# Attention with two heads in TensorE's row halves, and ten of sixteen token tiles projected during attention

## The diff under test

Q and K of two heads stand one above the other, each with three products of parts (48 rows, 50 with the maxima) in its half of the 128 partitions; the fourth product, low by low, is gone. Scores and maxima of a pair of heads are issued one after the other in the two halves. The three banks of maxima are one tensor; a pair of cells that starts at the first bank is one operation, and one instruction of VectorE reduces both. The causal mask of the maxima is added by two matmuls for a cell of four diagonal blocks. `project` does six token tiles, and VectorE measures the mean and the deviation of the other ten, whose statistics and the split weights go through DRAM. In each of the first ten groups one tile is projected: nine side cells take turns in the ring of banks, ScalarE reads them, and GpSimd normalises, splits and adds the bias of V. GpSimd also splits the row maxima, and ScalarE copies their transposes. The diff, cut (`ALONE` and `ASIDE_TOO` are the lists of cells, operations and their plan without and with side cells):

```diff
+SOON = 6
+ASIDE = TILES - SOON
...
+            def measure(e):
+                dve.wait_ge(xe_landed[e % 2], 16 * (e // 2 + 1))
+                for j in range(BLOCKS):
+                    dve.bn_stats(stats_e[:, e * BLOCKS + j, :], x_e[e % 2][:, j, :]).then_inc(measured, 1)
...
+            for t in range(SOON):
+                tile(t, t % 2, t + 1 < SOON)
...
+HALF = P // 2
+PAIRS_G = G // 2
+KMAX = 3 * HD
+KSCORE = KMAX + 2
+Q_STACK, K_STACK = (0, 0, 1), (0, 1, 0)
...
+def tile_cells(j):
+    cells = [("diag", j, j, [(h, i, i, 1) for i in ORDER]) for h in range(G)]
+    for a in range(2):
+        two = [(h, 2, 0, 2) for h in (a, a + 2)]
+        cells += [("two", j, j, [x]) for x in two] if (j, a) == (0, 1) else [("two", j, j, two)]
+    cells += [("three", j, j, [(h, 3, 0, 2) for h in (a, a + 2)]) for a in range(2)]
+    cells += [("ends", j, j, [(a, 1, 0, 1), (a + 2, 1, 0, 1), (a, 3, 2, 1), (a + 2, 3, 2, 1)]) for a in range(2)]
+    for c in reversed(range(j)):
+        cells += [("chunk", j, c, [(h, i, 0, BLOCKS)]) for i in ORDER for h in range(G)]
+    return cells
...
+SIDE = [(2, "turn", 0), (3, "turn", 1), (15, "qk", 0), (16, "qk", 1), (27, "qk", 2), (28, "qk", 3),
+        (36, "v", (0, 1)), (37, "v", (2,)), (38, "v", (3,))]
+SIDE_KINDS = ("turn", "qk", "v")
+NOT_REDUCED = ("rows", *SIDE_KINDS)
+assert len(SIDE) % BANKS == 0
+def max_ops(cells, first):
+    ops, y = [], 0
+    while y < len(cells):
+        two = (first + y) % BANKS == 0 and y + 1 < len(cells) and cells[y][0] not in NOT_REDUCED
+        two = two and cells[y][:4] == cells[y + 1][:4] and len(cells[y][4]) == len(cells[y + 1][4])
+        two = two and cells[y][4][0][0] % 2 != cells[y + 1][4][0][0] % 2
+        ops.append((y, y + 1) if two else (y,))
+        y += len(ops[-1])
+    return ops
...
-        q_st = [sb(f"q{k}", [KSCORE, G, S], F32R) for k in range(2)]
-        k_st = [sb(f"k{k}", [KSCORE, G, S], F32R) for k in range(2)]
+        q_st = [sb(f"q{k}", [P, PAIRS_G, S], F32R) for k in range(2)]
+        k_st = [sb(f"k{k}", [P, PAIRS_G, S], F32R) for k in range(2)]
...
+            def scale(n):
+                wait_apart(pool, x_landed, n * 32 + 32, passed_pool)
+                for j in range(BLOCKS):
+                    pool.tensor_scalar(xn[:, j], xn[:, j], norm[:, 0, j:j + 1], norm[:, 1, j:j + 1],
+                                       ALU.subtract, ALU.mult).then_inc(x_scaled, 1)
...
+            def split_side(n, nth, full, high, low_part):
+                pool.tensor_copy(high, full).then_inc(side_high, 1)
+                pool.wait_ge(side_high, n * SPLITS + (nth + 1))
+                pool.tensor_tensor(low_part, full, high.bitcast(F32), ALU.subtract).then_inc(side_low, 1)
...
-                for h in (2 * half, 2 * half + 1):
-                    ins = pe.matmul(ps_s[half][:, h % 2, first:], k_st[k][:, h, kb * P:(kb + 1) * P],
-                                    q_st[k][:, h, j * TILE + first:(j + 1) * TILE], start=True, stop=True)
+                for a in range(2):
+                    stack = slice(a * HALF, a * HALF + KSCORE)
+                    ins = pe.matmul(ps_s[half][:, a, first:], k_st[k][stack, half, kb * P:(kb + 1) * P],
+                                    q_st[k][stack, half, j * TILE + first:(j + 1) * TILE], start=True, stop=True)
                 ins.then_inc(score_psum, 1)
...
+            def maxima(k, cells, banks):
+                for nth in range(len(cells[0][4])):
+                    for cell, bank in zip(cells, banks):
+                        kind, _, j, c, segments = cell
+                        h, i, block_n, many = segments[nth]
+                        query, key, stack = (j * BLOCKS + i) * P, (c * BLOCKS + block_n) * P, slice(h % 2 * HALF, h % 2 * HALF + KMAX)
+                        first = nth * TILE // len(segments) if len(segments) > 1 else 0
+                        ins = pe.matmul(ps_m[:, bank, first:first + many * P], q_st[k][stack, h // 2, query:query + P],
+                                        k_st[k][stack, h // 2, key:key + many * P],
+                                        start=kind != "diag" or nth == 0, stop=kind != "diag")
+                        if kind != "diag" and nth == len(segments) - 1:
+                            ins.then_inc(cell_psum, 1)
...
+                for half in range(2 if cells[0][0] == "diag" else 0):
+                    for cell, bank in zip(cells, banks):
+                        a = cell[4][0][0] % 2
+                        rows = slice(a * HALF, a * HALF + HALF)
+                        picked = pick[rows, a, HALF:3 * HALF] if half == 0 else pick[rows, a, 0:2 * HALF]
+                        ins = pe.matmul(ps_m[:, bank].rearrange("p (i t n) -> p i t n", t=2, n=HALF)[:, :, half], picked,
+                                        low[rows, a].unsqueeze(1).to_broadcast([HALF, BLOCKS, HALF]), start=False, stop=half == 1)
+                        if half == 1:
+                            ins.then_inc(cell_psum, 1)
...
+            def side(n, kind, which, bank):
+                if kind == "turn":
+                    pe.wait_ge(x_scaled, n * BLOCKS + BLOCKS)
+                    for j in range(BLOCKS):
+                        ins = pe.transpose(ps_m[:, bank, j * P:(j + 1) * P], xn[:, j, which * P:(which + 1) * P], ident[:])
+                if kind == "qk":
+                    if which == 0:
+                        pe.wait_ge(side_low, n * SPLITS + (SPLITS + KT))
+                    for c in range(KT):
+                        for nth, (wh, xh) in enumerate(PASSES):
+                            ins = pe.matmul(ps_m[:, bank], w_s[wh][:, which // 2, c, which % 2 * P:(which % 2 + 1) * P],
+                                            xnT_s[xh][:, c], start=c == 0 and nth == 0,
+                                            stop=c == KT - 1 and nth == len(PASSES) - 1)
...
+            def op(n, k, pair, table, o, after=True):
...
+                for y in cells:
+                    held = table.cells[y - BANKS]
+                    if y - BANKS > table.own and not after:
+                        pe.wait_ge(reduced, table.over(n, table.reduced[table.own]))
+                    elif held[0] == "rows":
+                        pe.wait_ge(rows_ready, (n + held[1]) * TILES_B + (TILES_B - held[2]))
+                    elif held[0] in SIDE_KINDS:
+                        pe.wait_ge(side_read, n * CELLS_ASIDE + (table.side[y - BANKS] + 1))
+                    else:
+                        pe.wait_ge(reduced, table.over(n, table.reduced[y - BANKS] - (0 if y >= BANKS else table.reduced[-1])))
...
+            def group(n, k, pair, table, after=True):
                 for u in range(NU):
+                    for piece in range(PIECES):
+                        for o in table.plan[PIECES * u + piece]:
+                            op(n, k, pair, table, o, after)
+                        if piece < 2 and u + AHEAD < NU:
                             scores(n, k, u + AHEAD, piece)
+                        elif piece < 2 and after:
                             scores(n + 1, 1 - k, u + AHEAD - NU, piece)
+                    times_v(n, k, pair, u)
```

More of the change, by code:

```diff
@@ L159, in project @@
         stored = [sem(f"stored{k}") for k in range(2)]
+        xe_landed = [sem(f"xe_landed{k}") for k in range(2)]
+        measured, norm_step, norm_var, norm_std = sem("measured"), sem("norm_step"), sem("norm_var"), sem("norm_std")
+        norm_ready = sem("norm_ready")
+        kept = sem("kept")
         STORES = 4 + BLOCKS
@@ L190, in store, with load_aside @@
                         v_t[k][:, i].rearrange("p (g h) n -> p g (h n)", h=G)).then_inc(stored[k], 16)
[L192 to L199, removed]
+            def load_aside(e):
+                if e >= 2:
+                    sp.wait_ge(measured, (e - 1) * BLOCKS)
+                sp.dma_start(x_e[e % 2][:], x_in[(SOON + e) * TILE:(SOON + e + 1) * TILE, :].rearrange(
+                    "(j p) d -> p j d", p=P)).then_inc(xe_landed[e % 2], 16)
@@ L201, in _ @@
             sp.wait_ge(xn_ready, BLOCKS)
             sp.dma_start(x_t[0][:], x_in[2 * TILE:3 * TILE, :].rearrange("(j p) d -> p j d", p=P)).then_inc(x_landed[0], 16)
[L203 to L207, removed]
+            for e in range(2):
+                load_aside(e)
+            sp.wait_ge(w_low, 1)
+            for n in range(2):
+                sp.dma_start(w_all[n], w_s[n][:].rearrange("p n k d -> p (n k d)").bitcast(F32)).then_inc(kept, 16)
@@ L233, in _ @@
             split(0, 0)
[L234 to L238, removed]
+            for t in range(SOON):
+                tile(t, t % 2, t // 2, t + 1 < SOON)
         @block.scalar
@@ L267, in _ @@
             root(1)
[L268 to L272, removed]
+            for t in range(SOON):
+                tile(t, t % 2, t // 2, t + 1 < SOON, t + 2 < SOON)
+            act.wait_ge(norm_var, 1)
+            act.activation(small_e[:, 1, :], small_e[:, 0, :], ACT.Sqrt).then_inc(norm_std, 1)
         @block.vector
```

(230 more changed lines are left out.)

417 lines of the change are left out of this document (277 added, 140 removed).

## What the kernel has to compute

```python
def attention(x):                               # x (4, 2048, 256), after a layer norm
    q, k, v = (heads(x @ w + b) for w, b in ((wq, bq), (wk, bk), (wv, bv)))   # 16 heads of 16
    scores = einsum("bhqd,bhkd->bhqk", q, k) / sqrt(16)
    scores = where(tril(ones((2048, 2048))), scores, neg)
    attn = softmax(scores, axis=-1)
    return merge(einsum("bhqk,bhkd->bhqd", attn, v)) @ wo + bo
x = x + attention(layernorm(x))
x = x + experts(layernorm(x))                   # 8 gated experts, weighted per token; unchanged here
```

## The kernel as it stood

| | |
|---|---|
| time, median of 3 runs | 3522.78 us (3521.31 to 3526.68) |
| span of the profiled execution | 3529.3 us |
| mean granted TensorE clock, share of full | 0.966 |
| TensorE busy | 3294.7 us (93%) |
| VectorE busy | 2595.7 us (74%) |
| ScalarE busy | 1502.1 us (43%) |
| GpSimd busy | 507.1 us (14%) |

### Profiler output for the unedited kernel

One profiled execution on the slowest core, in us unless ns is written; L12 is line 12 of the kernel. 1 busy time (PEld: TensorE's weight loads), 2 busy tenths in 40 slices (PEclk: granted clock), 3 DMA queues, 4 the chain that ended last, 5 costly groups with the idle time before them and its releaser, 6 DMA issues. The chain is left out here.

```text
span 3529.3 us, 60870 instructions
## 1 busy us (share of the span) xinstructions
PE 3294.7 (93%) x19008; PEld 2223.8 (63%) x19008; DVE 2595.7 (74%) x5407; ACT 1502.1 (43%) x1911; POOL 507.1 (14%) x485
## 2 busy tenths in 40 slices
PE   6868999999999999999999999869999999999999
PEld 5644554554555555555555555458888888888888
DVE  7866776776777767777777777277777777777776
ACT  2312555555555555555555565622322222222221
POOL 5660100000010100000001000142111111111110
PEclk9976999999999999999999999989999999999999
DMA  5895322313322331331232231120000010010100
GB/s 188 290 242 78 52 45 49 61 30 56 55 42 43 54 66 33 55 55 35 51 55 44 47 50 40 36 72 25 25 31 26 28 40 25 25 31 25 38 12 13
DMA packets 190208, 200.26 MB, mean 57 GB/s; under 512 B 27952, under 2 KB 127664, under 8 KB 189872
## 3 DMA queue, kind: packets, MB, share of 16 engines
q1 hardware_dynamic: 189872, 196.06, 25.2%
HBM read 126.76 MB, written 69.21 MB: 56 GB/s over the span
## 5 line engine op out<-in xcount | busy, mean ns | idle before, releaser
L729 DVE TENSOR_REDUCE at_part<-at_psm 128x1 f32<-128x512 f32 (+2 forms) x1936 | 1242.5, 682 | 416.9 <-PE at_psm L784 295.3
L673 ACT ACTIVATE at_probs<-at_pss 128x1024 f32<-128x1024 f32 (+3 forms) x1280 | 1100.8, 896 | 915.5 <-PE at_pss L766 912.4
L784 PE MATMUL at_psm<-at_k,at_q 126*128 126x512 f32 (+3 forms) x2560 | 956.5, 421 | 35.2 <-DMA at_k<-k_lo 25.9
L766 PE MATMUL at_pss<-at_q,at_k 128*128 128x512 f32 (+3 forms) x2560 | 768.4, 386 | 74.4 <-DMA at_q<-m_all 50.9
L784 PEld LDWEIGHTS at_psm<-at_k,at_q 126*128 126x128 f32 x2560 | 486.2, 197 | 538.4 <-DVE at_part L729 385.6
L804 PE MATMUL at_pso<-at_probs,at_v 128*32 128x512 f32 (+3 forms) x5120 | 608.0, 547 | 0.1
L766 PEld LDWEIGHTS at_pss<-at_q,at_k 128*128 128x128 f32 x2560 | 459.7, 195 | 177.7 <-issue 67.8
L1031 ACT ACTIVATE fe_silu<-fe_psg 128x512 f32<-128x512 f32 x256 | 153.1, 598 | 896.2 <-PE fe_psu L1254 895.9
L664 POOL TENSOR_SCALAR_AFFINE_SELECT at_probs<-at_probs 128x512 f32<-128x512 f32 x256 | 163.2, 637 | 1857.7 <-ACT at_probs L673 1857.7
L1254 PE MATMUL fe_psg<-fe_x2s,fe_w_ex 128*128 128x512 f32 x1536 | 406.3, 399 | 20.9 <-DVE fe_h_f L1141 11.5
L1254 PE MATMUL fe_psu<-fe_x2s,fe_w_ex 128*128 128x512 f32 x1536 | 402.3, 396 | 0.0
(11 more groups left out here) (118 smaller groups left out, 1782.0 us busy)
## 6 DMA issues: line engine op xcount, KB each, us to landing
v_all<-pr_v SPq DMA_DIRECT2D x64, 256.0 KB, 4.2
at_q<-q_hi SPq DMA_DIRECT2D x128, 128.0 KB, 3.8
at_q<-q_lo SPq DMA_DIRECT2D x128, 128.0 KB, 4.9
at_k<-k_hi SPq DMA_DIRECT2D x128, 128.0 KB, 5.8
at_k<-k_lo SPq DMA_DIRECT2D x128, 128.0 KB, 6.2
at_v<-v_all SPq DMA_DIRECT2D x64, 256.0 KB, 3.9
pr_x<-in_L_attn_x_dram SPq DMA_DIRECT2D x16, 512.0 KB, 4.3
q_hi<-pr_qk_h SPq DMA_DIRECT2D x16, 512.0 KB, 2.8
```

Source lines behind the costliest of these rows:

```text
L673: act.activation(probs[u % RING][:, 2 * half:2 * half + 2, first:], ps_s[half][:, :, first:], ACT.Exp, scale=HD ** -0.5).then_inc(exp_read ...
L729: dve.tensor_reduce(part[:, j, h:h + len(segments), i, c], ps_m[y % BANKS][:, first:first + len(segments) * width].rearrange("p (a n) -> p ...
L766: ins = pe.matmul(ps_s[half][:, h % 2, first:], k_st[k][:, h, kb * P:(kb + 1) * P], q_st[k][:, h, j * TILE + first:(j + 1) * TILE], start= ...
L784: ins = pe.matmul(ps_m[y % BANKS][:, first:first + width], q_st[k][0:KMAX, h, query:query + P], k_st[k][0:KMAX, h, c * TILE:c * TILE + wid ...
```

## On the chip

The edit saved 7.6% of the run time.

The kernel took 3258.03 us (median of 4 runs, 3250.37 to 3260.99) against 3522.05 us before: a ratio of 0.9239, 95% interval 0.9222 to 0.9257, or 264 us less. It lies in the range of the prediction, 158 us above the 3100 that it named.

What follows compares the result with a forecast made beforehand. TensorE was taken to set attention's pace. Attention was to fall from 2000 to 1720 us (280 less) and projection by 135, with feed-forward unchanged: 3522 - 280 - 135 = 3107, predicted as 3100 us, range 2970 to 3270.

Steps and rivals of the forecast that it cites:

- the halves would overlap as the column groups of the product do: Attention on TensorE: matmuls of two heads in two row halves run side by side, as eight of 613 ns fit in 1.06 us.
- a plain group would take 100 us: Attention group without a projected tile: 100 us for 125, with two engines close and in-order waits on three banks.
- TensorE needing 89: TensorE per group: the product with V keeps about 38 us, the other 87 shrink to 51, so 89.
- VectorE 86: VectorE per group: some 47 paired reductions save 7 of its 93 us, so 86 remain.
- all scores and two thirds of the maxima pair up: Attention on TensorE: with this pairing, 87 us of a group shrink to about 0.6 of that, 51.
- the 7 us: VectorE in a group: some 47 reductions of two banks at once save 7 us, from about 150 ns fixed cost each.
- the moved projections were to gain: Ten of sixteen tiles leave the projection, 135 us less net; each makes its attention group 112 us instead of 100.
- 12 us in each of ten groups: Attention groups with a projected tile: 10.5 us more of TensorE and slots in the ring, so 112 us for 100.
- The 12 us allowed for measuring the ten: Projection stage: some 12 us for measuring ten tiles' statistics and the weights' round trip, off the 147 us saved.
- 117 expected: Attention, the nine groups with side cells after the first: 117 us less than before.
- 13 and 25: Attention: 13 us less in the first group, its loads and first maxima included, and 25 less in the last.
- The strongest way to the other side: Attention: halves do not overlap, groups stay 125 us, each projected tile costs 16 us, about 3550 us; chance of slower 0.05.

## Review

### Why the prediction was right in sign and in range, and 158 us short

**Main cause.** The gain is the overlap on TensorE: two heads in the two row halves let a score or maxima matmul run beside another. With everything of the change kept, but each of these matmuls made to read both halves, so that none ran beside another, the kernel took 3535.85 us, 1.004 of the kernel before; the change takes 3258.03. So without the overlap the rest of the change, taken together, gains nothing. A plain group, one in which no token tile is projected, went from 120.9 to 100.2 us by the overlap alone, at the full clock (2.4 GHz; half of it is 1.2) in both, and seven matmuls ahead of a product with V from 1.83 us to 1.14. The prediction had this right: it said that TensorE bounds attention, that the halves would overlap as the column groups of the product do, and that a plain group would take 100 us with TensorE needing 89 and VectorE 86. Four of the five plain groups show 100.1 to 100.4 at the full clock, TensorE busy for 92.4 to 93.0 and VectorE for 85.5; the fifth took 111.4.

Not each part of that sum was right. The prediction let all scores and two thirds of the maxima pair up; in a plain group 118 of 384 score and maxima matmuls start within 50 ns of the one before, 40 of these pairs two scores (80 were possible) and 35 a maximum and a score. And VectorE's 86 came out by luck: the 7 us were to come from reading two banks in one reduction, but with one reduction for each bank VectorE was busy for 88.0 us, 2.4 more. Most of the fall from 93.4 has other sources, such as the splitting of the row maxima, which kept VectorE for 4.1 us in a group before and moved to GpSimd and ScalarE.

The Trainium skill, "TensorEngine Tiling (Array Packing)", section "Theoretical Speedup", gives up to twice the speed for a contraction of at most 64 rows. The traces agree for matmuls of 48 and 50 rows and 512 columns, which start 3 to 7 ns apart in two halves, where those of 112 to 128 rows, and two of 50 rows in the same half, start some 235 ns apart; for the group as a whole it is 1.2 times (120.9 / 100.2), since the product with V keeps its 1.07 us for eight matmuls and TensorE waits more.

**What failed: the moved projections were to gain, and they lose.** The prediction took 135 us for ten tiles out of the projection and 12 us in each of ten groups for putting them back, a gain of 15. With eight of the ten put back ahead of attention the kernel took 3228.63 us, 29 less than the change. A tile ahead of attention costs 10.9 us there (87.5 us later for eight tiles), not 13.5. The prediction had divided the whole stage by sixteen, with the 20 us before TensorE's first matmul and the 15 after its last; ten tiles fewer let TensorE finish there 124 us earlier (at 97.1 for 221.3 us) and not 147. The 12 us allowed for measuring the ten were near: the loads of attention follow 28.3 us behind TensorE's last matmul there, for 14.8. A group that takes one in is longer by 12.8 us where nothing overlaps (133.7 for 120.9, both at the full clock) and by some 15 in the change (115.6 for 100.2, with the clock at 0.97). TensorE is the busiest engine in both places: of the 10.9 us of a tile ahead of attention it is busy for 10.1, and of the 12.8 in attention without overlap for 10.3. So a move hides little.

**What was left out: TensorE's clock.** The prediction worked at one clock throughout. The change's plain groups are 100.2 us at a mean clock of 1.00 and 111.4 at 0.89, the same instructions; its nine later groups with a projected tile last 115.6 to 126.6 us at 0.97 to 0.88. These nine were the largest miss: 40 us won of 117 expected. Of the 77 missing, some 46 are what they last over nine of the shortest, and 32 that even the shortest takes 115.6 us and not 112.

Part of these 46 us is no clock at all. Where the program goes back to the start of its loop over two groups, TensorE stands still for 2.9 to 3.7 us, four times in these nine groups (14 us) and once in the plain ones, and each time a spell at half the clock follows. With eight tiles moved back, other groups stood behind that place, and the pauses and spells went with it: 62 of the 66 us that its 13 plain groups lasted over 13 of the shortest are in the five that begin there. The kernel without overlap pauses as often, but its spells end after 3.4 to 6.8 us; in the change one lasted 23.9 us with TensorE busy for nearly all of it, and with the tiles moved back one lasted 41.0.

What else brings a spell stays open. In groups 2 to 15 the change spends 174 us at half the clock, the kernel without overlap 24. Spells stay when the tiles are moved back (143 us), so projecting tiles in attention is not their only cause; yet 120 of the 174 us begin in the nine groups that do it, without such a pause. TensorE waits more in the change, mostly for VectorE to free banks (idle for 7.8 of 100.2 us, for 2 of 120.9 without overlap), but that alone does not order the kernels: with both heads of a score pair in one half it was idle for 5.7 of 99.7 us and spent 225 us at half the clock. The Trainium skill, "TensorE: Matmul & The Clock Gate", section "Part 1: The HAM clock gate", says that the gate follows how busy TensorE was of late. The falls behind the pauses agree; the 23.9 us at half the clock with a busy TensorE do not follow from that sentence. No run varied the pauses or the waits by themselves.

**Small terms.** The first and last group win 5 and 9 us for 13 and 25: the first is mostly loads and its own maxima, and in the last TensorE has no maxima of a next group to overlap (95.0 us before, 85.8 after). Reading two banks in one reduction is worth less than the 7 us a group that were taken for it: with one reduction for each bank the kernel took 3296.13 us, 38 more than the change. The strongest way to the other side, halves that do not overlap and a time of about 3550, did not come about, but its time was near: with the overlap taken away it was 3536.

### What to carry to other kernels

Matmuls with at most half of the rows in use are worth stacking when TensorE sets the pace. Here it mattered little which two ran side by side: with score pairs in one half 111 matmuls of a group still found a neighbour, for 118. Work moved from one stage in which TensorE is the busiest engine into another gained nothing here; look for the stage in which the engine idles, and price the move by the length of a group with and without it. Price a tile by taking some away, not by dividing the stage by their number. When a change gives the busiest engine slack, look at the granted clock, and compare times at equal clock, before blaming the instructions; and look for pauses where the program's loop starts over.

### What the runs showed of the hardware that was not expected

Putting both matmuls of a score pair into one half left a plain group at 99.7 us, as against 100.2: 48 pairs of a maximum and a score had taken over much of the overlap, out of 111.

In every kernel here TensorE paused for 2.6 to 5.5 us where its loop over two groups started over, with nothing that the profile shows to wait for, and in all but one of the 31 cases the granted clock fell to half within 5 us of the pause's start. It then stayed there for 3.4 to 41.0 us, also with TensorE busy throughout (23.64 of 23.80 us).

The fixed part of a reduction of 512 columns, about 150 ns when it stands alone (worked out from 686 ns, against 552 for 384 columns), shows only in part in a run of them: three of 685 ns take 1.89 us, so that they start 600 ns apart. Joining two banks in one instruction (1224 ns) saves about 60 ns and not 150: 2.4 us in a group for 38 of them.
